# Where the experts of the last token tiles are chosen: two groups beside the shared expert instead of one

## The edit

`mix` chooses the experts of groups 0 to 2 only, and `last_lists` those of groups 3 and 4. In `mix` part 5 of a group, and the small matmuls with it, stand two slots behind part 4 where they stood one slot behind it (for group 3, before, parts 4 and 5 stood in one slot). In `last_lists` the engines interleave two choices with the units of the shared expert: both choices are made with the same buffers and the same PSUM tile.

```diff
+BESIDE = 2
...
-    LEFT = len(GROUPS) - 1
+    LEFT = len(GROUPS) - BESIDE
-    LISTED_AFTER = (4, 7, 14, 22)
+    LISTED_AFTER = (4, 7, 14, 21)
...
-                for part, after in enumerate((0, 1, 1, 2, 3, 3) if g == LEFT - 1 else range(6)):
+                for part, after in enumerate((0, 1, 2, 3, 4, 6)):
                     due.setdefault(t0 + n - 1 + ROUTE + after, []).append((g, part))
...
             for g, u in keep["lists_left"]:
                 route_lists(nc, pool, rt, d, g, (u,))
-            route_lists(nc, pool, rt, d, G, range(GROUPS[G][0], NT))
+            for g in (G - 1, G):
+                route_lists(nc, pool, rt, d, g, range(GROUPS[g][0], GROUPS[g][0] + GROUPS[g][1]))
...
             sh.gate_up(pe, 0)
             sh.gate_up(pe, 1)
+            route_pe(nc, pe, rt, G - 1, ps_r)
+            sh.gate_up(pe, 2)
+            sh.gate_up(pe, 3)
             route_pe(nc, pe, rt, G, ps_r)
             pe.wait_ge(rt["carried_sem"], G + 1)
             pe.wait_ge(rt["place_read_sem"], G + 1)
             nc.tensor.matmul(ps_r[:, 0:E], rt["ones"][:, :], rt["carry"][:, :], start=True, stop=True)\
                 .then_inc(rt["counted_sem"], 1)
-            sh.gate_up(pe, 2)
+            sh.gate_up(pe, 4)
             pe.wait_ge(rt["counts_read_sem"], 1)
             sh.down(pe, 0)
-            for V in range(3, LAST):
+            sh.down(pe, 1)
+            sh.down(pe, 2)
+            for V in range(5, LAST):
                 sh.gate_up(pe, V)
                 sh.down(pe, V - sh.LAG)
...
             for part in range(3):
+                route_act(nc, act, rt, G - 1, part)
+            sh.silu(act, 0)
+            sh.silu(act, 1)
+            sh.split_high(act, 0)
+            for part in range(3):
                 route_act(nc, act, rt, G, part)
-            for V in range(LAST):
+            for V in range(2, LAST):
                 sh.silu(act, V)
-                if V:
-                    sh.split_high(act, V - 1)
+                sh.split_high(act, V - 1)
...
-            route_dve(nc, dve, rt, logits, keep["logits_copied"], G, range(5), ps_r, NT)
+            route_dve(nc, dve, rt, logits, keep["logits_copied"], G - 1, range(5), ps_r, NT)
             sh.product(dve, 0)
             sh.product(dve, 1)
             sh.split_low(dve, 0)
+            route_dve(nc, dve, rt, logits, keep["logits_copied"], G - 1, (5,), ps_r, NT)
+            route_dve(nc, dve, rt, logits, keep["logits_copied"], G, range(5), ps_r, NT)
+            sh.product(dve, 2)
+            sh.split_low(dve, 1)
             route_dve(nc, dve, rt, logits, keep["logits_copied"], G, (5,), ps_r, NT)
             tile_owners(nc, dve, rt, picks, ps_r, NT, NTILE, keep["owned"])
-            for V in range(2, LAST):
+            for V in range(3, LAST):
                 sh.product(dve, V)
                 sh.split_low(dve, V - 1)
```

## The program it belongs to

```python
x = layernorm(x + attention(x, wq, wk, wv, wo))
scores = sqrt(softplus(x @ gate_w.T))              # 8 scores for each token
_, idx = top_k(scores + gate_b, 2)
cw = the scores at idx, zero elsewhere
y = sum over e of (cw[:, e, None] * silu(x @ w1[e].T) * (x @ w3[e].T)) @ w2[e].T
z = (silu(x @ sw1.T) * (x @ sw3.T)) @ sw2.T        # the shared expert
out = layernorm(x + y + z)
```

## Baseline

| | |
|---|---|
| median of 3 runs | 3652.56 us (3650.46 to 3666.4) |
| profiled execution, time | 3650.93 us |
| profiled execution, span | 3649.2 us |
| TensorE busy | 95% of the span |
| VectorE busy | 83% |
| ScalarE busy | 71% |
| GpSimd busy | 15% |
| 3070 to 3080 us: TensorE busy, granted clock | 7.07 us, 1.00 |
| 3080 to 3090 us | 4.45 us, 0.50 |
| 3090 to 3100 us | 4.86 us, 0.50 |
| 3130 to 3140 us | 2.48 us, 0.73 |
| 3140 to 3150 us | 1.94 us, 0.50 |

### One profiled run, no edit

How to read it: one execution, slowest core, us unless ns; L and a number is a source line. 1 busy time by engine, 2 the same in 40 slices (tenths; PEclk the granted TensorE clock), 3 DMA queues, 4 the chain that set the end, 5 groups by cost and what they waited for, 6 DMA issues and landing times. The chain is left out here.

```text
span 3649.2 us, 74033 instructions
## 1 busy us (share of the span) xinstructions
PE 3473.7 (95%) x29334; PEld 1582.9 (43%) x29335; DVE 3025.2 (83%) x3330; ACT 2596.3 (71%) x4882; POOL 552.7 (15%) x654
## 2 busy tenths in 40 slices
PE   8949999999999999999999999999999897899988
PEld 5623333333333333333333333333333354688854
DVE  4559999999999999999999999999999266444446
ACT  2207888888888888888888888888888655244433
POOL 3340111001001000100000010001001013466630
PEclk9968999999999999999999999999999998899999
DMA  4553010102101010201111020111101154466676
GB/s 134 150 181 92 24 44 23 23 14 62 23 14 54 22 25 14 57 16 26 40 31 23 20 57 13 23 30 46 23 14 50 56 185 152 136 118 115 116 152 183
DMA packets 119805, 235.34 MB, mean 64 GB/s; under 512 B 29377, under 2 KB 32865, under 8 KB 116417
## 3 DMA queue, kind: packets, MB, share of 16 engines
q1 hardware_dynamic: 71808, 116.87, 11.9%
q0 software_dynamic: 37936, 90.98, 11.2%
q10 hardware_dynamic: 9744, 23.07, 1.7%
HBM read 136.11 MB, written 93.65 MB: 63 GB/s over the span
## 5 line engine op out<-in xcount | busy, mean ns | idle before, releaser
L638 DVE TENSOR_REDUCE blockmax<-ps_m 128x2 f32<-128x1024 f32 x2048 | 2494.5, 1225 | 101.4 <-PE ps_m L532 79.1
L625 ACT ACTIVATE probs<-ps_s 128x512 f32<-128x512 f32 x4096 | 2224.2, 596 | 420.8 <-PE ps_s L564 409.4
L532 PE MATMUL ps_m<-kT,qT 48*128 48x512 f32 x4096 | 1491.7, 457 | 52.5 <-DMA qT<-scratch_q_parts 34.3
L564 PE MATMUL ps_s<-qT,kT 50*128 50x512 f32 x4096 | 1522.6, 449 | 18.2 <-ACT probs L625 18.2
L578 PE MATMUL ps_o<-probs,vs 128*32 128x256 f32 x16384 | 1296.4, 391 | 0.0
L564 PEld LDWEIGHTS ps_s<-qT,kT 50*128 50x128 f32 x4096 | 622.0, 185 | 861.9 <-ACT probs L625 799.8
L578 PEld LDWEIGHTS ps_o<-probs,vs 128*32 128x32 f32 x16384 | 329.2, 108 | 736.2 <-ACT probs L625 363.3
L532 PEld LDWEIGHTS ps_m<-kT,qT 48*128 48x128 f32 x4096 | 595.9, 187 | 92.9 <-DVE blockmax L638 55.7
L421 POOL COPY vs<-v_all 128x256 f32<-128x256 f32 x64 | 25.7, 402 | 2204.6 <-PE ps_o L578 2193.0
L1570 DVE TENSOR_TENSOR moe_hid<-ps_mu,moe_gated 128x256 f32<-128x256 f32 (+1 forms) x120 | 50.4, 420 | 142.2 <-PE ps_mu L1460 142.2
L1528 ACT ACTIVATE moe_gated<-ps_mg 128x256 f32<-128x256 f32 (+1 forms) x120 | 46.4, 386 | 162.1 <-PE ps_mg L1460 162.1
(11 more groups left out here) (200 smaller groups left out, 2272.4 us busy)
## 6 DMA issues: line engine op xcount, KB each, us to landing
qT<-scratch_q_parts SPq DMA_DIRECT2D x384, 64.0 KB, 2.2
scratch_q_parts<-stage SPq DMA_DIRECT2D x32, 512.0 KB, 6.2
kT<-scratch_k_parts SPq DMA_DIRECT2D x96, 128.0 KB, 4.6
scratch_total<-zero POOLq DMA_DIRECT2D x34, 256.0 KB, 8.6
xt<-in_xT SPq DMA_DIRECT2D x8, 1024.0 KB, 5.4
scratch_attnT<-result SPq DMA_DIRECT2D x256, 32.0 KB
attnT<-scratch_attnT SPq DMA_DIRECT2D x8, 1024.0 KB, 7.0
x<-in_x SPq DMA_DIRECT2D x32, 256.0 KB, 3.3
```

What stands on the lines that cost most here:

```text
L532: last = nc.tensor.matmul(ps[:, side, :], qT[r][rows, u * P:(u + 1) * P], kT[kr][rows, kb * CH:(kb + 1) * CH], start=True, stop=True)
L564: nc.tensor.matmul(ps_s[q % RING][:, :], kT[r // NCH % 2][rows, s * P:(s + 1) * P], qT[r % NQ][rows, x // 2 * CH:(x // 2 + 1) * CH], start ...
L625: nc.scalar.activation(probs[s % NR][:, j * CH:(j + 1) * CH], ps_s[q % RING][:, :], ACT.Exp).then_inc(probs_ready, 1)
L638: nc.vector.reduce_max(blockmax[rr % 2][:, :, u, kb], ps[:, :, :], AX.X).then_inc(max_scores_read, 1)
```

## Measured

Change in run time: +0.37%.

The changed kernel took 3667.56 us, median of 6 runs (3663.72 to 3675.65), against 3652.99 us for the kernel before (6 runs, 3649.31 to 3666.4). The ratio is 1.0037, 95% interval 1.0024 to 1.0049: slower, by some 13 us (the medians differ by 14.6).

The account below looks back on a forecast made before the run. The prediction took GpSimd's chain as the bound: block start near 3086 + 13 idle + 28 of issues = 3127 us against 3122.3, plus 5 us. It forecast 3656 us, range 3647 to 3665.

Parts of the forecast that it names:

- GpSimd's chain: Around the end of mixing: GpSimd's indirect DMAs, one per 1.27 us, then list reload and first gathers, set the time.
- 13 us for group 3's choice: Block after mixing: GpSimd stands idle 13 us for group 3, where before it had ten issues to make.
- 28 us for 22 entries: Block after mixing: after the idle time GpSimd makes 22 issues, 28 us, the last ending near 3127 us.
- in the shadow of group 3's entries: Block after mixing: group 4 is placed while GpSimd makes its 22 issues.
- The gathers behind it move alike: After GpSimd's last issue: the gathers shift by the same plus 5 us.
- the next block starts some 10 us earlier: End of mixing: GpSimd's last work there is group 2's issues, so the next block starts near 3086 against 3096.1 us.
- the entries of group 2 to start about 1 us earlier: In mixing: group 2's 14 issues start about 1 us earlier than 3065.38.
- the saving: In mixing: counting a slot later saves 1.6 us per group, about 3 for the first.
- -10 + 15 = +5 us: Mixing to GpSimd's last issue: block starts some 10 us earlier, last issue ends near 3127 against 3122.3, plus 5 us.
- slow case: Mixing gains nothing, VectorE being its limit already; the 13 us and two extra issues are paid in full: about 3666 us.

## Review

### Why the prediction was wrong

The main cause of the measured loss is GpSimd. It writes 64 list entries at one per 1.27 us, and the experts can only start when the last is written and the lists are loaded back. The change moved the choice of group 3 (six tiles) from the mixing of the attention's output into the following block, beside the shared expert. There GpSimd stood idle for 16.96 us in one piece, with nothing to list until group 3 was placed; before, it waited 6.22 us for group 3 inside mixing and 4.54 us at the edge between the blocks. The last entry was issued 41.7 us after that block began, where it had been 26.2 us, and mixing gave back only 7.1 us of that. With ten entries of group 2 left over for this gap, nothing else changed, the ratio to the kernel before fell from 1.0037 to 1.0008, and the time from the start of mixing to the first expert tile from 246.6 to 239.1 us (234.6 us before the change). The second cause, 4.6 us, is that its last entries and the reload then met big transfers on the DMA engines.

Right: that GpSimd's chain, and not TensorE, sets the end. The prediction counted 13 us for group 3's choice and 28 us for 22 entries, 41 us together; 41.7 us were measured. Group 4 was placed in the shadow of group 3's entries, as said, and TensorE's matmuls for the shared expert ended near 3134.9 us, before the lists were back at 3143.8. That GpSimd's gap, and not the interleaved work of the shared expert, cost the time is what the kernel with the ten entries left over shows.

Wrong, the larger term: "The gathers behind it move alike", by which everything after the last entry was to cost the same. It cost 3.6 us more. From the last entry's issue to the list back in SBUF it took 10.8 us instead of 6.2, plus 4.6 us; the gathers, now clear of the big transfers, took 1.0 us less. The prediction looked at when GpSimd would issue, and not at what else would then be on the DMA engines. The shared expert's second load left 213.4 us after mixing began in both kernels (the end of its issue), but GpSimd's last entry left 8.4 us later, so three transfers of 1 MB met the last entries and the reload; the DMA engines were 95% busy there where they had been 2%. With these transfers held until the lists were back, the waits fell from 5.22 and 4.99 us to 1.44 and 3.30, and the time from the start of mixing to the first expert tile from 246.6 to 240.9 us. Which of the three did the harm stays open. The Trainium skill, page "DMA: Bandwidth & Descriptors", section "Issuing engines are not separate DMA queues", says that transfers started by different engines run on the same DMA engines and interleave. By that rule, the trace agrees: GpSimd waited 3.30 us for its reload with SyncE's transfers held and 4.99 us beside them.

Wrong in size: "the next block starts some 10 us earlier". From the start of mixing it came 7.1 us earlier. The prediction expected the entries of group 2 to start about 1 us earlier, from 5 to 6 us saved by the later counts, less the slot by which the places are put off; they started 1.3 us later (152.9 us after mixing began, against 151.6), and took 18.6 us where they had taken 18.0. TensorE's stalls did vanish (2.38 us of waiting, and 5.29 us matmuls that became 3.66). But VectorE's count of group 2 came only 2.2 us earlier, and the added slot cost 3.5 us. The mis-sized term is the saving, taken as 3 us for the first group and 1.6 us for the next: from group 0's count to group 1's it was 1.5 us (37.9 us instead of 39.4), from group 1's to group 2's 0.8 us (37.2 instead of 38.05). The 1.6 us were VectorE's two waits for TensorE behind the stall, 0.80 and 0.84 us. They went, but its next wait for ScalarE grew from 2.11 to 3.05 us: ScalarE, which loads an activation table twice in that slot, 1.28 us each, was the next limit. The prediction had named this limit and set it too far off.

The sum: -10 + 15 = +5 us was forecast, -7.1 + 15.5 + 4.6 - 1.0 = +12.0 us was measured. Of the 7.0 us between them 3.6 come from the work behind the last entry, 2.9 from mixing and 0.5 from the block. The rest of the distance to 3667.6 us lies between executions: the 5 us were added to 3650.93 us, the time of a single execution, where the median of the kernel before was 3652.99 us in the comparison, and the changed kernel's profiled execution, 3665.34 us, had lost 2.3 us ahead of mixing, where nothing was changed. Holding the transfers and carrying the ten entries together brought the kernel level with the one before, ratio 0.9995 (0.9985 to 1.0004), so no third cost of that size is hidden, unless the 0.9 us by which the list then comes back faster than in the kernel before covers one. The time, 3667.6 us, lay above the range. The 3666 us that the prediction gave for its slow case came from another reason (no gain in mixing at all) than the one measured.

The later count of places, the other half of the change, is not the cause: alone it made the kernel faster, ratio 0.9988 (0.9977 to 0.9998), and the move of group 3 alone made it slower, 1.0025 (1.0014 to 1.0036). The two are not independent: with group 3 still chosen in mixing, the later count shortened GpSimd's wait for it from 6.22 to 1.15 us; with group 3 moved out, it only delayed group 2's entries, which had become the last work of mixing.

### What to carry to other kernels

When work is moved behind a block's edge, look at the engine that feeds on it, and ask what that engine will do between the edge and the first result: here the cure is to leave it some old work for the gap. Then lay the new times of all transfers over each other: a short transfer on the critical path costs its usual time only while the big ones are elsewhere. Freeing an engine from a stall pays as much as the next engine in the chain can use, here 0.8 us of about 4 in one group; and work put off by a slot pays for that slot in full, here 3.5 us.

### What the runs showed of the hardware

An indirect DMA of 128 list entries costs GpSimd 0.96 us, in most rows, and a gap of 0.30 us, in every kernel here, with the DMA engines 2% or 95% busy. Their landing is another matter: the last ones were there 1.44 us after the wait began with the transfers of 1 MB held back, and 5.22 us beside them, though each carries only 128 entries of 8 bytes. In the kernel before it was 2.28 us, with the DMA engines 2% busy as well; why that is more than 1.44 us stays open.

The edge between two blocks has a price that depends on which engine ends last. The block beside the shared expert began 3.7 to 3.9 us after the end of GpSimd's last list entry where that was the last work, and 1.8 us after VectorE's last instruction where GpSimd was through 7.5 us earlier.

ScalarE's load of an activation table took 1.28 us, and its next instruction began 0.01 to 0.02 us after it, in the block beside the shared expert.
